# Delta of the routed layer as 16 row products a tile, scaled on the way out, and the key masks as products

**Trace summary.** The page is one execution under the profiler, slowest core; times in us unless marked ns, Lnnn a source line. Parts: engine busy times, 40 slices in busy tenths (PEclk is TensorE's granted clock), DMA queues, the critical chain, the costliest instruction groups (busy, mean ns, idle before and its releaser), DMA issues.

```text
span 896.1 us, 18895 instructions
## 1 busy us (share of the span) xinstructions
PE 854.1 (95%) x4964; PEld 673.3 (75%) x4964; DVE 647.6 (72%) x1965; ACT 536.0 (60%) x1724; POOL 257.2 (29%) x407
## 2 busy tenths in 40 slices
PE   4378999999999999999999999999999999999998
PEld 2255878788787878788787878878787887878666
DVE  3365868779686877869687777968677796868654
ACT  2577756566665656666665566656656666656421
POOL 2437322314132321413132141413223141323112
PEclk9658999999999999999999999999999999999999
DMA  6725040220404022030403113040311204040000
GB/s 205 191 62 138 2 98 20 58 59 7 109 1 98 18 64 52 20 95 1 98 18 79 37 39 76 1 107 9 86 30 48 67 5 111 1 98 19 14 12 23
DMA packets 31274, 51.05 MB, mean 57 GB/s; under 512 B 8696, under 2 KB 16888, under 8 KB 31252
## 3 DMA queue, kind: packets, MB, share of 16 engines
q1 hardware_dynamic: 30164, 49.48, 21.4%
q0 software_dynamic: 1088, 1.31, 0.9%
HBM read 9.60 MB, written 8.39 MB: 20 GB/s over the span
## 4 chain that ended last, share of the span: by engine, by line
PE 89%; DVE 3%; ACT 3%; DMA 2%; issue 1%; POOL 1%; SPq 0%; DVEq 0%; POOLq 0%; ACTq 0%
PE ps_vec L1275 20%; PE ps_acc L1316 19%; PE ps_acc L1287 10%; PE ps_vec L1241 9%; PE ps_s L1176 7%; PE ps_t L1195 4%; PE ps_turn L1218 3%; PE ps_o L1218 3%; PE ps_t L1199 2%; PE ps_o L1255 2%; PE ps_turn L1306 2%; PE ps_o L1306 2%; PE ps_vec L1232 1%; PE ps_vec L1117 1%; PE ps_vec L1116 1%
## 5 line engine op out<-in xcount | busy, mean ns | idle before, releaser
L633 ACT ACTIVATE work<-ps_t 128x512 f32<-128x512 f32 x192 | 115.9, 603 | 115.3 <-DVE ps_t L878 113.8
L878 DVE TENSOR_TENSOR ps_t<-ps_t,mask_t 128x256 f32<-128x256 f32 (+1 forms) x192 | 100.0, 521 | 101.5 <-PE ps_t L1195 61.9
L608 ACT ACTIVATE ps_s<-ps_s,row_min 128x128 f32<-128x128 f32 x256 | 88.6, 346 | 85.4 <-DVE row_min L862 83.6
L1176 PE MATMUL ps_s<-k_stack,q_stack 96*128 96x256 f32 x512 | 110.8, 300 | 17.0 <-DMA q_stack<-q_l 9.5
L1176 PEld LDWEIGHTS ps_s<-k_stack,q_stack 96*128 96x128 f32 x512 | 94.9, 196 | 42.2 <-DMA q_stack<-q_l 10.1
L862 DVE CUSTOM_DVE_ANT_0 ps_s<-ps_s,mask 128x256 f32<-128x256 f32 x256 | 118.7, 464 | 0.0
L610 ACT ACTIVATE ps_s<-ps_s,row_min 128x256 f32<-128x256 f32 x256 | 114.5, 447 | 0.0
L859 DVE CUSTOM_DVE_ANT_0 ps_s<-ps_s,mask 128x128 f32<-128x128 f32 x256 | 75.6, 295 | 47.5 <-PE ps_s L1176 43.1
L1275 PE MATMUL ps_vec<-at_h,xt_h 128*128 128x512 f32 x256 | 106.0, 414 | 1.5 <-DVE shared_a L932 1.4
L493 POOL TENSOR_TENSOR shared_a<-shared_a 128x1024 f32<-128x1024 f32 x32 | 62.0, 1936 | 150.7 <-DVE shared_a L939 150.7
L1316 PE MATMUL ps_acc<-bt_h,ut_h 128*128 128x512 f32 x256 | 100.8, 394 | 0.1
(11 more groups left out here) (165 smaller groups left out, 2018.9 us busy)
## 6 DMA issues: line engine op xcount, KB each, us to landing
q_stack<-q_h SPq DMA_DIRECT2D x128, 128.0 KB, 2.3
q_stack<-q_l SPq DMA_DIRECT2D x64, 128.0 KB, 2.3
out<-shared_a SPq DMA_DIRECT2D x32, 256.0 KB, 2.0
k_stack<-k_h SPq DMA_DIRECT2D x128, 32.0 KB, 1.9
shared_a<-a_t SPq DMA_DIRECT2D x2, 1024.0 KB, 7.9
k_stack<-k_l SPq DMA_DIRECT2D x64, 32.0 KB, 1.8
shared_a<-b_t SPq DMA_DIRECT2D x2, 1024.0 KB, 6.0
work<-w_q SPq DMA_DIRECT2D x4, 256.0 KB, 3.8
```

What stands on the lines that cost most here:

```text
L608: nc.scalar.activation(ps_s[:, h % 2, 0:P], ps_s[:, h % 2, 0:P], ACT.Exp, scale=-1.0, bias=row_min[:, c, g, 0:1], accum_out=row_sum[:, c, ...
L633: nc.scalar.activation(dst.rearrange("p g q -> p (g q)"), ps_t[:, :], ACT.Exp, scale=-1.0).then_inc(prob_ready, 1)
L878: nc.vector.tensor_tensor(tiles, tiles, mask_t[:, :].unsqueeze(1).broadcast_to([P, 2 if j < 2 else GROUP, P]), ALU.add).then_inc(masked, 1)
L1176: mm = nc.tensor.matmul(ps_s[:, h % 2, t * S:(t + 1) * S], q_stack[0:STACK, c, g, t, :], k_stack[0:STACK, c, :], start=True, stop=True)
```

**Old kernel.**

| what | before |
|---|---|
| median of 3 runs | 898.49 us |
| the profiled execution's own time | 897.85 us |
| its span in the trace | 896.1 us |
| TensorE busy | 854.1 us (95%) |
| VectorE busy | 647.6 us (72%) |
| ScalarE busy | 536.0 us (60%) |
| GpSimd busy | 257.2 us (29%) |
| share of TensorE in the chain that ended last | 89% |
| of that, delta products (line 1316) | 19% |
| start of the same product group in two successive blocks | 449.97 and 501.60 us |

**Task.**

```python
# x is layernorm(h): 16 x 256 tokens, 512 wide; 64 arrows (a) of 16 numbers (r)
vecs = einsum('arh,bsh->bsar', A, x)
arrows = norm(vecs, axis=-1)
_, idx = top_k(arrows, 4)
routes = one_hot(idx, 64).sum(-2) / 4             # 0 or 1/4
v = einsum('bsa,bsar->bsr', routes, vecs)         # 16 numbers a token
delta = einsum('bsa,ajr,bsr->bsj', routes, B, v)
base = einsum('bsh,jh->bsj', x, W) + bias
h = h + base + delta

# attention before it: 16 heads, 4 key heads, causal
scores = where(j > i, -inf, q k^T / sqrt(32) + ...)
w = softmax(scores)
```

**Patch.**

`u`, its turns, its split and the three-pass chunks are gone. VectorE writes the route twice side by side, one transpose turns it, and ScalarE copies it to `route_t` (128 rows: 64 arrows twice). `b_t` is held as 16 slabs `bt`, the high part of each in 64 partitions and its low part in the other 64, so that one fp32r pass of `route_t` and slab r gives the sum over the chosen arrows. Each of these 16 products a tile lands in a PSUM bank of its own, and is multiplied by `v_sum[:, r]` on the way out: the odd r by VectorE, which sums them in `part_sum` together with the bias and the base product, the even r by ScalarE into one of four buffers, which GpSimd adds to `h1` in `result`; GpSimd joins both sums. The causal mask is added in PSUM by a product of the identity and the mask in fp32r; VectorE's `mask_out` is gone. `sum_arrows` adds halves twice before its reduction. The order on every engine is new, and `b_t` is loaded and split in four pieces later on.

```diff
@@ VectorE
-            def mask_out(b, c, j):
...
-                nc.vector.tensor_tensor(tiles, tiles, mask_t[:, :].unsqueeze(1).broadcast_to([P, 2 if j < 2 else GROUP, P]),
-                                        ALU.add).then_inc(masked, 1)
...
             def sum_arrows(f, t):
...
-                nc.vector.tensor_reduce(out=v_sum[:, :], in_=routed[:, :].rearrange("p (a r) -> p r a", r=R),
+                nc.vector.tensor_tensor(routed[:, 0:AR // 2], routed[:, 0:AR // 2], routed[:, AR // 2:AR],
+                                        ALU.add).then_inc(halved, 1)
...
+                nc.vector.tensor_tensor(routed[:, 0:AR // 4], routed[:, 0:AR // 4], routed[:, AR // 4:AR // 2],
+                                        ALU.add).then_inc(halved, 1)
...
+                nc.vector.tensor_reduce(out=v_sum[:, t, :], in_=routed[:, 0:AR // 4].rearrange("p (a r) -> p r a", r=R),
                                         axis=AX.X, op=ALU.add).then_inc(vsum_ready, 1)
-            def ut_lo(f, t, h):
...
-            def finish(f, t):
...
-                nc.vector.tensor_tensor(result[:, t, :], ps_acc[:, :], result[:, t, :], ALU.add).then_inc(result_ready, 1)
+            def combine(f, t, r, ps):
...
+                nc.vector.scalar_tensor_tensor(out=part_sum[:, t, :], in0=ps, scalar=v_sum[:, t, r:r + 1], in1=last,
+                                               op0=ALU.mult, op1=ALU.add).then_inc(combined, 1)
+            def add_base(f, t):
...
+                nc.vector.tensor_tensor(part_sum[:, t, :], ps_acc[:, :], part_sum[:, t, :], ALU.add).then_inc(combined, 1)
@@ ScalarE
-            def ut_hi(f, t, h):
...
+            def scale_out(f, t, r, ps):
...
+                after_apart(act, added, f, TT * NS, slot_before(t, r))
+                act.wait_ge(row_done, f * (TT * R) + t * R + r + 1)
+                nc.scalar.activation(scaled(t, r), ps, ACT.Copy, scale=v_sum[:, t, r:r + 1]).then_inc(scaled_ready, 1)
@@ GpSimd
-            def add_bias(b, t):
...
-            def spread(f, t):
...
+            def add_scaled(f, t, r):
...
+                nc.gpsimd.tensor_tensor(result[:, t, :], last, scaled(t, r), ALU.add).then_inc(added, 1)
+            def join(f, t):
...
+                nc.gpsimd.tensor_tensor(result[:, t, :], result[:, t, :], part_sum[:, t, :], ALU.add).then_inc(result_ready, 1)
@@ TensorE
             def score_by_key(b, c, j):
...
+                nc.tensor.matmul(tiles, ident_r[:, :], mask_r[:, :].unsqueeze(1).broadcast_to([P, 2 if j < 2 else GROUP, P]),
+                                 start=False, stop=True).then_inc(tp_done, 1)
-            def u_turn(f, t, h):
...
-            def delta_chunk(f, t, k):
...
-                for j, (lhs, rhs) in enumerate(((ut_h, bt_h), (ut_h, bt_l), (ut_l, bt_h))):
-                    mm = nc.tensor.matmul(ps_acc[:, :], lhs[:, k, :], rhs[:, w], start=False,
-                                          stop=(k == RC - 1 and j == 2))
+            def route_turn(f, t):
...
+                nc.tensor.transpose((ps_o[:, :], ps_o[:, :])[t][:, 0:P], route[:, :, :].rearrange("p i a -> p (i a)"),
+                                    ident[:, :]).then_inc(rt_done, 1)
+            def row_product(f, t, r, ps, *users):
...
+                free(*users)
+                nc.tensor.matmul(ps, route_t[:, t, :], bt[:, r * D:(r + 1) * D], start=True, stop=True).then_inc(row_done, 1)
...
+                    row_product(f, 0, 5, ps_acc[:, :], (combined, f, TT * NC, 2))
                     vec_chunk(f, 1, 3)
...
+                    row_product(f, 0, 6, ps_vec[:, 1, :], (combined, f, TT * NC, 3))
```

More of the change, by code:

```diff
@@ L78, in tower_kernel @@
         result = shared_a[:, 0:2 * D].rearrange("p (t n) -> p t n", t=TT)
[L79 to L85, removed]
-        routed = squares
-        u = shared_a[:, 6 * D:6 * D + AR]
+        squares = shared_a[:, 2 * D:2 * D + AR]
+        routed = squares
+        part_sum = shared_a[:, 4 * D:6 * D].rearrange("p (t n) -> p t n", t=TT)
+        x = sb("x", [P, D])
+        arrows = sb("arrows", [P, NA + TOPK])
+        struck = squares[:, 0:NA + TOPK]
+        top8 = squares[:, P:P + 8]
+        route = sb("route", [P, 2, NA])
+        route_t = sb("route_t", [P, TT, P], F32R)
+        v_sum = sb("v_sum", [P, TT, R])
+        scaled_own = sb("scaled_own", [P, 2, D])
         w_emb = shared_a[:, 4 * D:5 * D]
@@ L242, in tower_kernel @@
         vsum_ready = sem("vsum_ready")
[L243 to L248, removed]
+        halved = sem("halved")
+        rt_done = sem("rt_done")
+        rt_ready = sem("rt_ready")
+        row_done = sem("row_done")
+        scaled_ready = sem("scaled_ready")
+        added = sem("added")
+        combined = sem("combined")
         result_ready = sem("result_ready")
@@ L275, in tower_kernel, with scaled, slot_before @@
         heads = [(c, g) for c in range(KV) for g in range(GROUP)]
+        by_dve = [1, 3, 5, 7, 9, 11, 13, 15]
+        by_act = [r for r in range(R) if r not in by_dve]
+        ND, NS = len(by_dve), len(by_act)
+        NC = ND + 1
+        def scaled(t, r):
+            k = (t * NS + by_act.index(r)) % 4
+            return scaled_own[:, k, :] if k < 2 else shared_a[:, (4 + k) * D:(5 + k) * D]
+        def slot_before(t, r):
+            k = t * NS + by_act.index(r)
+            return k - 3 if k >= 4 else max(i for i in range(2 * NS) if i % 4 == k) + 1 - 2 * NS
         pieces = []
-        for weight, hi, lo, n in ((w_o, wo_h, wo_l, 1), (a_t, at_h, at_l, 2), (w_t, wt_h, wt_l, 1), (b_t, bt_h, bt_l, 2)):
+        for weight, hi, lo, n in ((w_o, wo_h, wo_l, 1), (a_t, at_h, at_l, 2), (w_t, wt_h, wt_l, 1)):
             src = weight.rearrange("(c p) n -> p c n", p=P)
@@ L479, in rstd_ffn @@
                                         ALU.pow).then_inc(rstd2_ready, 1)
-            def add_bias(b, t):
[L482 to L487, removed]
-            def spread(f, t):
[L491 to L496, removed]
+            def add_scaled(f, t, r):
+                i = by_act.index(r)
+                if isinstance(f, int) and (f, t, i) == (0, 0, 0):
+                    pool.wait_ge(rows_lo, 3)
+                after_apart(pool, scaled_ready, f, TT * NS, t * NS + i + 1)
+                if i == 0:
+                    after_apart(pool, stored[t], f, 16, 0)
+                    after(pool, h1_ready, f, TT, t + 1)
+                    last = h1[:, t, :]
+                else:
+                    after(pool, added, f, TT * NS, t * NS + i)
+                    last = result[:, t, :]
+                nc.gpsimd.tensor_tensor(result[:, t, :], last, scaled(t, r), ALU.add).then_inc(added, 1)
+            def join(f, t):
+                after_apart(pool, combined, f, TT * NC, (t + 1) * NC)
+                after(pool, added, f, TT * NS, (t + 1) * NS)
+                nc.gpsimd.tensor_tensor(result[:, t, :], result[:, t, :], part_sum[:, t, :], ALU.add).then_inc(result_ready, 1)
             def split(i):
@@ L506, in iteration @@
                 fresh = more and not first(n)
[L507 to L512, removed]
+                if isinstance(b, int) and b == 0:
+                    split(0)
+                if isinstance(b, int) and b == 0:
+                    split(1)
                 if fresh:
                     double(n)
-                if isinstance(n, int) and n == 0:
-                    split(0)
                 if attn:
@@ L519, in iteration @@
                 if ffn:
-                    spread(f, 0)
+                    add_scaled(f, 0, 0)
+                    add_scaled(f, 0, 2)
+                if isinstance(b, int) and b == 0:
+                    split(2)
                 if fresh:
                     rstd_attn(n)
-                if isinstance(b, int) and b == 0:
[L524 to L530, removed]
+                if ffn:
+                    add_scaled(f, 0, 4)
+                    add_scaled(f, 0, 6)
+                    add_scaled(f, 0, 8)
+                    add_scaled(f, 0, 10)
+                if isinstance(b, int) and b == 0:
+                    split(3)
                 if attn:
@@ L533, in iteration @@
                 if ffn:
-                    spread(f, 1)
-                if isinstance(b, int) and b == 0:
-                    split(3)
+                    add_scaled(f, 0, 12)
+                    add_scaled(f, 0, 14)
+                    join(f, 0)
+                    add_scaled(f, 1, 0)
+                    add_scaled(f, 1, 2)
+                    add_scaled(f, 1, 4)
+                    add_scaled(f, 1, 6)
+                    add_scaled(f, 1, 8)
+                if attn:
+                    rstd_ffn(b, 0)
                 if live(n + 1):
                     gather(n + 1)
+                if ffn:
+                    add_scaled(f, 1, 10)
+                if attn:
+                    rstd_ffn(b, 1)
+                if ffn:
+                    add_scaled(f, 1, 12)
+                    add_scaled(f, 1, 14)
+                    join(f, 1)
                 if fresh:
```

(186 more changed lines are left out.)

529 lines of the change are left out of this document (241 added, 288 removed).

**Effect.** The kernel now needs 1.8% more time.

The kernel got slower: 914.91 us median (913.82 to 917.09) against 898.42, each of four executions; the ratio is 1.0185, with a 95% interval from 1.0164 to 1.0207. The profiled execution took 915.09 us, its span is 913.3 us.

A forecast was written before the change was run, and what follows sets the result against it. TensorE was taken to bound the kernel: 3.4 us less a block, about 54 us over 16 blocks, gives 844 us; 11 us of waits and a few us at the end make 858 us, between 838 and 892.

The forecast's parts named there:

- 12.9 us a block off TensorE: TensorE's queue: 12.9 us a block leave and 9.5 come, 3.4 us less a block, about 54 us over 16 blocks.
- three engines at 65 to 83%, in fixed order: Steady blocks: VectorE, ScalarE and GpSimd this busy make TensorE wait some 0.7 us a block, 11 us in all.
- The rival: Late evictions and stretched VectorE SBUF passes: TensorE waits 0.16 us at each row product, about 925 us; slower had 0.14.
- about 40 us of VectorE's work in a block: VectorE: masks and other work leave, 18 PSUM passes come, so it stays near 40 us of a 48 us block.
- the 0.69 of a plain add: VectorE's drains: 18 PSUM passes a block at about 0.69 us each.
- long sum: VectorE: the long sum was counted among the work that leaves it, with no size of its own.
- 0.60: ScalarE's drains: 16 passes of 0.60 us for four, about 39 us.
- a few us: End of the kernel: the last tiles' serial GpSimd adds outlast TensorE by a few us.
- 1.9 us a block for the mask products: TensorE: twelve new mask products, eight of 256 columns costing 1.0 us and four of 512 costing 0.9.

**Why the prediction was wrong.**

**The main cause.** The change did take some 3.4 us of work a block off TensorE, but TensorE waited 3.3 us a block longer: over thirteen steady blocks, measured between TensorE's first turns of x, which open a block's routed layer, a block took 51.62 us before and 51.56 after. The stretches ahead of these blocks and behind them grew by 8.5 and 9.4 us, and that made the kernel 16.5 us slower. The largest single wait in the block came from a part that looked like a side matter. The sum over the arrows had become two adds of halves and a short reduction, and in the second tile of each block the second add ran against GpSimd's new adds. With only that sum put back to one reduction, the kernel took 900.2 us; with GpSimd's adds cut to 32 columns it took 891.2 us, less than before the change.

**TensorE's work was forecast rightly.** The prediction took 12.9 us a block off TensorE and put 9.5 on. In the trace a row product adds 0.23 us and a mask product 0.12 or 0.23, as was reckoned from the rows of the kernel before. The product count is that of the code. So some 3.4 us a block were free.

**The step that failed** was "three engines at 65 to 83%, in fixed order, will make TensorE wait some 0.7 us a block". The extra waiting was 51.56 - (51.62 - 3.4) = 3.3 us. The starts of TensorE's products give the same: in these blocks a product of 512 columns usually starts 0.230 us ahead of the next, one of 256 columns 0.118, a transpose of 128 columns 0.108, and the time beyond these distances grew from 2.4 to 5.7 us a block. Of the 5.7, 2.4 stand ahead of row products, half of that in one place, and 0.5 ahead of the turns of the route. The mean shares were about right (VectorE 85%, ScalarE 78, GpSimd 60), but a wait is not read from a share. From the first tile's drains to the second tile's first drains, VectorE's steps follow one another almost without a gap (22.3 of the 24 us from 418 to 442 us), and TensorE's row products wait behind them. The largest wait, 1.06 us a block, stood behind one add of 256 columns that took 1.27 us there; in the first tile, with no GpSimd add beside it, the same add took 0.43.

**The rival named this mechanism and put it in the wrong place.** The forecast's strongest way to a slower time spoke of GpSimd's stream of adds that stretches VectorE's passes over SBUF, and of late drains, with a wait of 0.16 us at each of the 32 row products, 5.1 us a block, and 925 us in all. The stretch was there: the add of 256 columns took 1.27 us or more beside a GpSimd add against 0.43, the scaling of e (another pass over SBUF, once a block) 1.39 us against 0.47 with GpSimd's adds cut (1.1 in the kernel before, which had GpSimd work of its own). But nearly all of the waiting stood at 7 of the 32 row products and came to 2.4 us a block, and the drains themselves were not stretched (747 and 748 ns with and without GpSimd's load). They read one operand from PSUM. That 925 lies near the measured 914.9 is partly luck: by the rival each block would have grown by 1.7 us, and it was the ends that grew.

The Trainium skill, SBUF — State Buffer, section Who interferes with whom, states that a VectorE instruction with two SBUF inputs contends with a GpSimd instruction that reads SBUF, that one with at most one SBUF input outside the two-port modes does not, and that the one that comes second is blocked until the first is done. The trace agrees: the add of 256 columns and the scaling of e, which have two SBUF inputs and started behind a GpSimd add, grew, and each of the 15 long adds of 256 columns ended 0.28 or 0.29 us after GpSimd's; the drains from PSUM and the one-input reduction (1,916 ns beside GpSimd's adds, 1,900 in the kernel before) did not grow. GpSimd was blocked too: its add that started 0.08 us behind VectorE's add of 512 columns took 1.74 us, where 1.3 is usual.

**VectorE's share.** The forecast was about 40 us of VectorE's work in a block; one block shows 43.45. Two terms were too small. The drain that scales and adds takes 0.745 us, not the 0.69 of a plain add. And the "long sum" didn't leave: its three steps take 680 + 831 + 593 ns on average where the one reduction took 1,900. ScalarE's drain takes 0.69 us, not 0.60. With VectorE's drains cut to 32 columns the kernel still took 905.2 us, with ScalarE's cut 906.7, so these sizes were not the main matter.

**The ends were forecast as "a few us".** At the end, the last blocks' products are drained with no other work to fill TensorE. The granted clock, 1.00 in the steady windows and in the last 26 us of the kernel before, averages 0.68 from 890 to 913 us; after waits of 1.28 and 1.02 us row products start 0.43 us apart (898.95 to 901.09) in place of 0.23, the lower of the two levels (1.2 GHz). GpSimd's serial adds close the run: the last row product starts at 905.03 us, the last add ends at 910.18. With GpSimd's adds cut, the stretch behind the thirteen steady blocks was 5.7 us shorter, one shorter block among them. At the start nothing had been forecast. The thirteen blocks began 8.5 us later, and the masks as products alone, put into the kernel before, moved that point by 5.9. Over the first 138 us the granted clock averaged 0.83 before, 0.81 with the masks alone and 0.78 after. How the rest divides between the new order of loads and splits and this lower clock wasn't tried.

**The masks.** The prediction charged TensorE 1.9 us a block for the mask products and took 6.3 us a block of masks off VectorE. In the kernel before, the masks alone as products took 918.2 us, 19.8 more, with a block longer by 1.0 us. So TensorE was charged for work that VectorE had done for nothing, as long as TensorE is the engine that is full. What VectorE's masks would cost in the changed kernel, where TensorE waits for VectorE, was not tried.

**What stays open.** With VectorE's drains and GpSimd's adds both cut, a block still takes 49.93 us, 1.7 above what TensorE's remaining work would leave, and the kernel 881.9 us, where 858 had been forecast. Neither engine's load explains that. By the starts of the products some 1.0 us of it stands ahead of row products and turns of the route, in gaps under 0.4 us each, and no long wait is left; the order of single steps between engines is likely, and was not isolated.

**What to carry to other kernels.**

Work taken off the full engine pays only up to the next path, and that path is a sequence of single steps in one block, not an engine's mean share: look for the stretch in which another engine runs without a gap, and price that. Before GpSimd gets a stream of SBUF adds, list VectorE's instructions with two SBUF inputs that lie on the path; turning one pair of adds and a short reduction back into one reduction was worth 14.8 us here, with everything else the same. Price the start and the end apart from the steady blocks, for they have nothing to hide a chain of drains.

**What the runs showed of the hardware.**

- GpSimd and VectorE block each other over SBUF, whole instruction by whole instruction: an add of 256 columns that started behind a GpSimd add took 1.27 to 1.40 us and ended 0.28 or 0.29 us after it, 15 times of 15, and 0.42 or 0.43 us without one; the scaling of e (304 columns) took 1.39 us in the steady blocks, and 0.47 with GpSimd's adds cut to 32 columns.
- A drain of 512 columns from PSUM that scales by a column and adds took 745 ns on VectorE, against 692 for a plain add there; on ScalarE the copy with a column as its scale took 692, against 586 for a plain copy.
- Twelve more products a block, 1.9 us of TensorE by their pace, lengthened a full TensorE's block by 1.0 us only: a queue that is busy 99.9% by the profile still had gaps between the starts of its products, 2.4 us a block beyond their usual distances, and 1.6 with the masks in.
